# A graph-attention front: turned parts of eight graphs held in memory, value products moved behind them in the order of work

**Profile.** How to read it: one execution, slowest core, us unless ns; L and a number is a source line. 1 busy time by engine, 2 the same in 40 slices (tenths; PEclk the granted TensorE clock), 3 DMA queues, 4 the chain that set the end, 5 groups by cost and what they waited for, 6 DMA issues and landing times. The chain is left out here.

```text
span 961.9 us, 15541 instructions; the slowest of 8 cores (948.2 to 961.9 us)
## 1 busy us (share of the span) xinstructions
PE 866.0 (90%) x6000; PEld 526.3 (55%) x6000; DVE 790.8 (82%) x1216; ACT 678.8 (71%) x806; POOL 282.3 (29%) x144
## 2 busy tenths in 40 slices
PE   2899996782998999999999999999949999999998
PEld 2789995662443444444444444444425655766787
DVE  4677767998989999999998999999768846768852
ACT  3899992994986899898888888888454353353640
POOL 1111110000443444344344434344211031333420
PEclk9999998555899999999999999999968999999999
DMA  8488844567476688887889888777240002213001
GB/s 238 125 254 259 254 167 150 179 157 224 143 200 217 197 273 252 238 245 239 241 262 275 239 242 214 207 234 256 94 103 19 23 1 66 67 44 110 2 23 67
DMA packets 59610, 163.49 MB, mean 170 GB/s; under 512 B 5648, under 2 KB 28688, under 8 KB 55440
## 3 DMA queue, kind: packets, MB, share of 16 engines
q1 hardware_dynamic: 56944, 158.31, 52.9%
q0 software_dynamic: 2592, 4.20, 3.1%
HBM read 147.61 MB, written 19.07 MB: 173 GB/s over the span
## 5 line engine op out<-in xcount | busy, mean ns | idle before, releaser
L970 PE MATMUL c_p_u<-c_masked,wh 128*128 128x512 f32 x904 | 398.2, 598 | 7.7 <-DVE c_masked L1215 6.0
L970 PEld LDWEIGHTS c_p_u<-c_masked,wh 128*128 128x128 f32 x904 | 171.3, 191 | 213.9 <-issue 205.1
L919 POOL TENSOR_TENSOR c_acc<-c_acc,c_prob 128x1024 f32<-128x1024 f32 x48 | 134.4, 2801 | 195.1 <-ACT c_prob L1065 132.0
L1065 ACT ACTIVATE c_prob<-c_y,exp_bias,bend_sign 128x1024 f32<-128x1024 f32 x128 | 157.0, 1232 | 34.9 <-DVE c_masked L1215 21.3
L1215 DVE TENSOR_TENSOR c_masked<-c_prob,adjr 128x1024 f32<-128x1024 f32 x128 | 167.7, 1328 | 2.8 <-issue 1.6
L1202 DVE SCALAR_TENSOR_TENSOR c_y<-c_p_e,line_scale,c_y 128x1024 f32<-128x1024 f32 x127 | 156.2, 1263 | 5.6 <-ACT c_y L1047 5.0
L1047 ACT ACTIVATE c_y<-eb,relu_bias,relu_scale 128x1024 f32<-128x1024 f32 x125 | 152.4, 1232 | 1.6
L288 PE MATMUL a_pw<-a_wt_hi,d_adjt 128*128 128x256 f16 x512 | 89.7, 277 | 4.7 <-DVE d_adjt L198 2.5
L288 PE MATMUL a_pw<-a_wt_lo,d_adjt 128*128 128x256 f16 x256 | 71.0, 277 | 0.0
L919 POOL TENSOR_TENSOR c_acc<-c_prob 128x1024 f32<-128x1024 f32 x16 | 46.3, 2891 | 62.4 <-ACT c_prob L1065 62.4
L486 ACT ACTIVATE b_signs<-b_tb,ecol 128x1024 bf16<-128x1024 f32 x48 | 51.0, 1137 | 11.6 <-DMA b_tb<-tau_dram 10.9
(11 more groups left out here) (398 smaller groups left out, 1568.9 us busy)
## 6 DMA issues: line engine op xcount, KB each, us to landing
adjr<-in_adj_t SPq DMA_DIRECT2D x128, 512.0 KB, 8.0
wh_dram<-d_adjt SPq DMA_DIRECT2D x16, 1024.0 KB, 11.2
wh<-wh_dram SPq DMA_DIRECT2D x16, 1024.0 KB, 11.8
d_zx<-in_x SPq DMA_DIRECT2D x8, 1024.0 KB, 9.6
b_tb<-tau_dram SPq DMA_DIRECT2D x16, 512.0 KB, 4.8
eb<-e_dram SPq DMA_DIRECT2D x16, 512.0 KB, 7.2
adjr<-in_adj SPq DMA_DIRECT2D x16, 512.0 KB, 3.4
c_rinv_all<-z_dram SPq DMA_DIRECT2D x15, 512.0 KB, 5.9
```

The costliest lines, as they stand in the source:

```text
L919: e.tensor_tensor(acc[:, b % 2, :], first, prob[:, g % PR, :], ALU.add).then_inc(acc_done, 1)
L970: mm = e.matmul(p_u[:, o, half(h)], w, p, start=(t == 0 and n < 2), stop=(t == T - 1 and n >= len(terms) - 2), skip_group_check=True)
L1065: e.activation(prob[:, g % PR, :], y[:, g % YR, :], ACT.Exp, bias=shift[:, t, b:b + 1], scale=sg[:, t:t + 1]).then_inc(exp_done, 1)
```

**Old kernel.**

| | before |
|---|---|
| time, median of 3 runs | 962.69 us (961.68 to 965.49) |
| span of the profiled execution, core 0 (slowest of 8) | 961.9 us |
| spans of the cores | 948.2 to 961.9 us |
| PE busy | 866.0 us (90%) |
| DVE busy | 790.8 us (82%) |
| ACT busy | 678.8 us (71%) |
| POOL busy | 282.3 us (29%) |

**Computes.**

```python
# x (16, 1024, 256), adj (16, 1024, 1024), float32
h = maximum(_layernorm(x, axis=-1), 0.0)
Wh = einsum('bnf,of->bno', h, W)             # values of every node
ei = Wh @ a1; ej = Wh @ a2
att = ei[:, :, None] + ej[:, None, :]
att = _bn(att, g1, b1)                       # means over batch and rows: all graphs are needed
att = where(att >= 0, att, ALPHA * att)
att = _bn(att, g2, b2)
att = softmax(att, axis=2) * adj
h_prime = _bn(einsum('bij,bjo->bio', att, Wh), g3, b3)
x = x + elu(h_prime)
# layers 1 to 3 follow, each behind a LayerNorm and a ReLU
```

**Patch.** The turned parts of eight graphs are held (`HELD = 8`, was 2); the added buffers are ones that the attention stage uses later. The loops over graphs are replaced by one written-out order for each engine. Graph 0's products stay where they were; graphs 1 to 8 are turned with few or no products between, and products follow behind in turn, with 27 of the 64 pairs placed behind the last graph's `ef`: to the middle of graph 12 between the products of the chain, the rest between the counts of graphs 0 to 8, with their takes among the signs. Stores of graphs 10 to 15 are issued between the threshold loads. All normalised tiles stay on ScalarE, as before (`ON_POOL = 0`). The turned banks are now two of their own, and the products use two that belonged to the first logits. A half of `turn` waits for four tiles and not for eight.

```diff
+    homes = [rows16[:, 0:2], rows16[:, 2:4], in_half(flat(ahead["wh"][0])), in_half(flat(ahead["wh"][1])),
+             in_half(flat(early["own"][1])), rest16[:, 0:2], rest16[:, 2:4]]
+    hth = [in_half(ahead["eb"][0][:])[:, 0]] + [home[:, 0] for home in homes]
+    htl = [in_half(ahead["eb"][1][:])[:, 0]] + [home[:, 1] for home in homes]
+    HELD = len(hth)
...
+    def turn(e, b, k):
+        e.wait_ge(h_ready, b * ON_ACT + (T // 2 if k == 0 else ON_ACT))
...
+        after(e, htl_ready, (b - 1) * 2 + k + 1)
...
+    def turned_high(e, b, k):
+        e.wait_ge(h_turned, b * 2 + k + 1)
+        if b >= HELD and k == 0:
+            e.wait_ge(wh_done, (b - HELD + 1) * G)
+            e.wait_ge(ef_graphs, b - HELD + 1)
...
+    STORED_AT = {0: 10, 3: 11, 4: 12, 6: 13, 9: 14, 12: 15}
...
         e.dma_start(tau_dram, tau_rows[:]).then_inc(tau_stored, 16)
-        e.wait_ge(tau_stored, 16)
         for b in range(B):
             k = b % TAUS
+            if b in STORED_AT:
+                nodes["store_wh"](e, STORED_AT[b])
+            if b == 0:
+                e.wait_ge(tau_stored, 16)
...
+    # tensor
+            turn(e, 2, 0)
+            ef(e, 1)
+            turn(e, 2, 1)
+            turn(e, 3, 0)
+            ef(e, 2)
...
+            turn(e, 12, 0)
+            wh_pair(e, 4, 3)
+            ef(e, 11)
+            turn(e, 12, 1)
+            wh_pair(e, 5, 0)
...
+            ef(e, 15)
+            wh_pair(e, 8, 3)
+            wh_pair(e, 9, 0)
+            tables["sum_e"](e)
...
+            tables["turn_tau"](e)
...
+            wh_pair(e, 12, 3)
+            tables["count"](e, 0, {5: (13, 0)})
+            tables["count"](e, 1, {3: (13, 1)})
+            tables["count"](e, 2, {0: (13, 2), 5: (13, 3)})
...
+            tables["count"](e, 8, {3: (15, 3)})
...
+    # scalar
+            turned_high(e, 15, 1)
+            take(e, 7, 3)
+            take(e, 8, 0)
...
+            take(e, 12, 1)
+            tables["sign"](e, 0, {1: ((12, 2),), 4: ((12, 3),)})
+            tables["sign"](e, 1, {7: ((13, 0), (13, 1))})
...
+            tables["sign"](e, 8, {1: ((15, 2),), 7: ((15, 3),)})
```

More of the change, by code:

```diff
@@ L143, in wh_low, with load_x, load_weights @@
         e.tensor_tensor(parts[:, :, 1, :], whole, parts[:, :, 0, :], ALU.subtract).then_inc(low_done, 1)
[L145 to L156, removed]
+    def load_x(e, b):
+        if b >= XS:
+            e.wait_ge(h_ready, (b - XS + 1) * ON_ACT)
+            after(e, hp_ready, (b - XS + 1) * ON_POOL)
+        e.dma_start(xin[b % XS][:], x[b].rearrange("(t p) d -> p t d", p=P)).then_inc(x_loaded[b % XS], 16)
+    def load_weights(e):
         e.dma_start(wt32[:], wt.rearrange("(k p) o -> p k o", p=P)).then_inc(w_loaded, 16)
@@ L159, in sync, with store_wh, constants @@
         e.dma_start(a32[:], a12.rearrange("p (k c) -> p k c", c=2)).then_inc(w_loaded, 16)
[L160 to L171, removed]
+    def store_wh(e, b):
+        for g in (PLAIN[-1], LOW[-1]):
+            after_pair(e, b, g)
+        e.dma_start(wh_dram[b], wh[b % 2][:]).then_inc(wh_stored[b % 2], 16)
+    def constants(e):
         e.memset(ident[:], 0.0).then_inc(consts, 1)
@@ L180, in gpsimd @@
         e.wait_ge(consts, 5)
[L182 to L223, removed]
@@ new lines, in rstds, with pool_values @@
+    def rstds(e, b):
+        e.wait_ge(ln_var, b + 1)
+        after(e, h_ready, (b - 1) * ON_ACT)
+        after(e, hp_ready, (b - 1) * ON_POOL)
+        e.tensor_tensor(rstd[:, b % 2, :], ve[:], keep["minus_half"][:, 0:T], ALU.pow).then_inc(ln_rstd, 1)
+    def pool_values(e, b):
+        e.wait_ge(ln_shift, b + 1)
+        after(e, h_turned, b * 2)
+        for t in range(ON_ACT, T):
+            e.tensor_scalar(h[:, t, :], xin[b % XS][:, t, :], rstd[:, b % 2, t:t + 1], shift[:, b % 2, t:t + 1],
+                            ALU.mult, ALU.add).then_inc(hp_ready, 1)
@@ new lines, in shifts, with turned_low @@
+    def shifts(e, b):
+        e.wait_ge(ln_rstd, b + 1)
+        after(e, h_ready, (b - 1) * ON_ACT)
+        after(e, hp_ready, (b - 1) * ON_POOL)
+        e.scalar_tensor_tensor(shift[:, b % 2, :], sums[:], -0.5, rstd[:, b % 2, :],
+                               ALU.mult, ALU.mult).then_inc(ln_shift, 1)
+    def turned_low(e, b, k):
+        e.wait_ge(hth_ready, b * 2 + k + 1)
+        hi = hth[b % HELD][:, :, nodes(k)]
+        if k == 1 and ON_POOL:
+            e.scalar_tensor_tensor(htl[b % HELD][:, :, nodes(k)], turned[k][:], 0.0, hi, ALU.max, ALU.subtract).then_inc(htl_ready, 1)
+        else:
+            e.tensor_tensor(htl[b % HELD][:, :, nodes(k)], turned[k][:], hi, ALU.subtract).then_inc(htl_ready, 1)
@@ new lines, in stats, with stats_end, weight_parts @@
+    def stats(e, b):
+        e.wait_ge(x_loaded[b % XS], (b // XS + 1) * 16)
+        for t in range(T):
+            e.bn_stats(st[:, t, :], xin[b % XS][:, t, :]).then_inc(ln_stats, 1)
+    def stats_end(e, b):
+        after(e, ln_shift, b)
+        row_stats_end(e, b, T, D, st, small, sums, ve, (ln_stats, ln_small, ln_var))
+    def weight_parts(e):
+        e.wait_ge(w_loaded, 48)
+        split(e, wt_hi[:], wt_lo[:], wt32[:], (w_hi_done, 1), w_lo_done)
+        e.wait_ge(u_done, 1)
+        e.tensor_copy(u32[:], u_ps).then_inc(u_copied, 1)
+        e.wait_ge(u_copied, 1)
+        split(e, u_parts[:, :, 0:2], u_parts[:, :, 2:4], u32[:], (w_hi_done, 2), w_lo_done)
@@ L228, in vector @@
             e.tensor_tensor(col[:].rearrange("p t b -> p b t"), ef_ps[:, :, :, c], ef_low[:, :, :, c], ALU.add).then_inc(keep["ef_ready"], 1)
[L230 to L266, removed]
@@ L268, in tensor, with h_values @@
-    def tensor(e, tables_first):
+    def h_values(e, b, tiles):
+        if tiles[0] == 0:
+            e.wait_ge(ln_shift, b + 1)
+            after(e, h_turned, b * 2 - 1)
+        else:
+            after(e, h_turned, b * 2)
+        for t in tiles:
+            e.activation(h[:, t, :], xin[b % XS][:, t, :], ACT.Relu, bias=shift[:, b % 2, t:t + 1],
+                         scale=rstd[:, b % 2, t:t + 1]).then_inc(h_ready, 1)
+    def turned_high(e, b, k):
[3 more added lines that the diff above has]
+            e.wait_ge(ef_graphs, b - HELD + 1)
+        e.activation(hth[b % HELD][:, :, nodes(k)], turned[k][:], ACT.Relu if k == 1 and ON_POOL else ACT.Copy).then_inc(hth_ready, 1)
@@ new lines, in take, with banks_taken @@
+    def take(e, b, g):
+        e.wait_ge(wh_done, b * G + g + 1)
+        if g == 0 and b >= 2:
+            e.wait_ge(wh_stored[b % 2], (b // 2) * 16)
+        if g in PLAIN:
+            plain, whole = tiles_of(wh, b, g, False)
+            e.activation(plain, whole, ACT.Copy).then_inc(plain_done, 1)
+        if g in LOW:
+            parts, whole = tiles_of(whs if b else wh, b, g, True)
+            e.activation(parts[:, :, 0, :] if b else parts, whole, ACT.Copy).then_inc(high_done, 1)
+    def banks_taken(e):
+        e.wait_ge(low_done, B)
@@ L276, in tensor @@
         e.wait_ge(consts, 5)
[L278 to L306, removed]
@@ L332, in nodes_programs @@
-    return dict(sync=sync, gpsimd=gpsimd, vector=vector, scalar=scalar, tensor=tensor, last_low=last_low, taken=taken)
+    def turn(e, b, k):
+        e.wait_ge(h_ready, b * ON_ACT + (T // 2 if k == 0 else ON_ACT))
+        if k == 1:
+            after(e, hp_ready, (b + 1) * ON_POOL)
+        after(e, htl_ready, (b - 1) * 2 + k + 1)
+        for t in range(T // 2):
+            for d in range(KD):
+                mm = e.transpose(turned[k][:, d, t * P:(t + 1) * P], h[:, k * T // 2 + t, d * P:(d + 1) * P], ident[:])
+        mm.then_inc(h_turned, 1)
@@ new lines, in products, with ef @@
+    def products(e, dst, parts):
+        for n, (ht, part) in enumerate(parts):
+            mm = e.matmul(dst[:, 0:part.shape[-1]], ht, part, start=(n == 0), stop=(n == len(parts) - 1), skip_group_check=True)
+        return mm
+    def ef(e, b):
+        e.wait_ge(htl_ready, (b + 1) * 2)
+        e.wait_ge(w_lo_done, 2)
+        for t in range(T):
+            tile = slice(t * P, (t + 1) * P)
+            terms = [part for k in range(KD) for part in (
+                (hth[b % HELD][:, k, tile], u_parts[:, k, :]), (htl[b % HELD][:, k, tile], u_parts[:, k, 0:2]))]
+            mm = products(e, ef_ps[:, b, t, :], terms)
+        mm.then_inc(ef_graphs, 1)
@@ new lines, in wh_pair @@
+    def wh_pair(e, b, g):
+        e.wait_ge(htl_ready, (b + 1) * 2)
+        if b * G + g >= BANKS:
+            after_pair(e, *divmod(b * G + g - BANKS, G))
+        for t in (g, g + G):
+            hi, lo = (part[b % HELD][:, :, t * P:(t + 1) * P] for part in (hth, htl))
+            terms = [part for k in range(KD) for part in (
+                (hi[:, k, :], wt_hi[:, k, :]), (hi[:, k, :], wt_lo[:, k, :]), (lo[:, k, :], wt_hi[:, k, :]))]
+            mm = products(e, bank_of(b, g)[:, t // G, :], terms)
+        mm.then_inc(wh_done, 1)
@@ L477, in tensor, with sign, first_bends @@
```

(381 more changed lines are left out.)

144 lines of the change are left out of this document (88 added, 56 removed).

**Effect.** The kernel needs nearly the same time, 0.46% more.

| | before | after |
|---|---|---|
| time, median of 17 runs each | 963.55 us | 968.15 us |
| ratio after to before | | 1.0046 (1.0024 to 1.0067), slower by 0.46% |
| spans of the cores in the profiled execution | 948.2 to 961.9 us | 951.8 to 969.7 us |
| their mean | 954.0 us | 960.1 us |

What follows compares the result with a forecast made beforehand. It took TensorE and ScalarE as full in the node stage, VectorE as pacing the chain, VectorE and ScalarE as full in counting. -15 + 3 + 7 = -5 us, taken as -7 for closing stalls, gave 955.5 us, range 943 to 971.

Steps and rivals of the forecast that it cites:

- The node stage: Turning of the sixteen graphs: 26 fewer takes on full ScalarE ahead of the last turned graph, earlier half-turn; 15 us less.
- The chain: Threshold operations behind the columns: some 19 takes and 16 pairs fill idle engines, but order and store waits add 3 us.
- the store ahead of the first sign: In the chain: graph 10's store is issued only when thresholds are ready, before ScalarE's first comparison; part of the 3 us.
- The counting stage: Comparisons against thresholds: 14 pairs' takes at 0.5 us on a ScalarE without room add 7 us, none won back after graph 8.
- four low parts: On VectorE in the counting stage: four remainders of 0.418 us each were said to hide among the comparisons.
- The clock: TensorE's clock had to stay up through the chain, which it now spends multiplying, for the forecast gain to hold.
- the rival: Counting stage at half clock: 12 pairs of about 2.5 us make TensorE set the pace, about 974 us; slower overall 0.22.

**Why the prediction was wrong.**

The prediction saw the node stage, in which the sixteen graphs are turned, shorten by 15 us because ScalarE sheds 26 of its takes there (the written order gives 25; a pair is twelve products that form two tiles of values, a take is ScalarE's copy of them out of their bank), added 3 us for the chain of small operations that finds the thresholds and 7 for the counting stage, took 2 more off for stalls that might close, and came to 955.5 us. Measured: the columns came 5.6 us earlier, the chain up to the first sign grew by 5.9 us, the comparisons took 6.8 us more, and the kernel became slower by 0.46%.

**The node stage, forecast -15 us, measured -5.6 us: the step that failed, and the main cause of the outcome.** The amount of work moved was judged rightly, the order was not read. The prediction took every take that leaves ScalarE as time won, as if ScalarE stayed full throughout. But the change turns graphs 2 to 7 with hardly a product between and lets 31 pairs pile up behind them. In the first half ScalarE and VectorE are both nearly full (46.45 and 43.73 of 48 us, 5.9 us a graph), and the granted clock of the thinly used TensorE falls to 0.50; in the second TensorE is the fuller engine (50.18 of 54 us at full clock, 8.8 us a graph), and ScalarE, which waits for it and is busy for 45.93 of 54 us, loses 8.1 us. With the same 31 pairs spread two or three to a graph, and the order behind the columns left as it was, ScalarE was busy for 42.00 of 42 us from 84 to 126 us on every core, a graph took 6.9 us, and the attention columns came at 135.8 us: 16.2 us earlier than in the kernel before, 10.6 earlier than in the changed one. That turned the kernel from 0.46% slower into 0.26% faster (ratio 0.9974, 0.9949 to 0.9998). The same edit also moved the early stores of values and some of VectorE's work, and what part these and the lowered clock had beside the overfull second half was not separated. On four of the eight cores another 5 us were lost at the turn between the halves; one of these waited there for an input load (5.3 us) and a store of values (3.8 us), and the kernel's time is that of its slowest core.

The Trainium skill, page "Perfetto Trace Analysis", section "Optimization Strategy", says that interleaving may help where a kernel has regimes with different most-contended engines. The trace agrees: the change made two such regimes out of one, and the kernel in which they were interleaved had its columns 10.6 us earlier.

**The chain, forecast +3 us, measured +5.9 us to the first sign: mis-sized.** The prediction charged the stores and small waits. The term is TensorE's own throughput. Behind the last columns stand 29 of the 64 pairs, and not the 27 of the description: 17 in the chain, where the prediction counted 16, and 12 among the counts. ScalarE takes 15 of the 17 ahead of its first sign (a sign is a comparison on ScalarE); at 1.31 us a pair they are 19.6 us of products in TensorE's order, beside the small sums, and the chain with its handover had 16.6 us. So the sign waits for them: 22.5 us in every kernel that kept the 17 pairs whole, 19.2 us with ten of twelve products left out of each, where on most cores the sign then waited for a threshold load. Stores cut to an eighth let the first comparison start 2.3 us sooner and ended the counting at the same time; so the cause given for the 3 us, the store ahead of the first sign, did not set it as long as the pairs were whole. The small sums in TensorE's order, held up by the pairs, cost 2.3 us up to the thresholds, and 1.6 of them went with the products.

**The counting stage, forecast +7 us, measured +6.8 us: right in size, partly by luck, as its cause was only half right.** The prediction named ScalarE's takes, 14 at 0.5 us. With the takes cut to one column the comparisons took 1.5 us less, with the products cut to a sixth 0.9 us less, with pairs and takes both gone (in the kernel with evenly placed pairs) 3.7 us less. Takes and products each fill the stage when the other is relieved. The other 2.4 us remain with neither: between the first and the last comparison VectorE then waits 1.1 us for threshold loads and 0.4 us for TensorE in the mean, where it waited for nothing in the kernel before, and one low part with its wait takes 1.1 us on core 0. The prediction also let four low parts (remainders of taken values, formed on VectorE) hide there; but VectorE was busy for 53.08 of 53.10 us of this stage before, and they take 1.7 us of its time.

**The clock: the condition held, but for one core.** The prediction needed TensorE's clock to stay up through the chain and into the counting, and named 974 us for a half clock there. It stayed at 1.00 up to 186 us, some 14 to 21 us into the counting, on all eight cores, and 974 us did not come. On core 2 it fell to 0.50 by 198 us, with pairs still among the counts, and in the 6 us behind that TensorE was full and VectorE and ScalarE were busy for 3.22 and 3.06 us: this is what the rival describes, for one window on one core, the slowest of that execution. Elsewhere the clock fell where the prediction did not look, in the thin half of the node stage.

**What to carry to other kernels.**

When work is moved off a full engine, ask for each stretch, not for the stage, which engine is full afterwards: here one even stage became two uneven ones, and the engine that was relieved stood idle for another. Spread a backlog evenly as soon as its inputs exist, and put no more into a latency chain than its length divided by the piece: as an estimate, 16.6 us by 1.31 us holds 12 pairs, and not 17; no run tried 12. A stage that two engines fill is not shown to be bound by one until each was relieved alone and both together.

**What the runs showed of the hardware.**

The clock fell in a stretch where TensorE was busy for most of the time: in two windows of the changed kernel's first half, between 54 and 66 us, it was busy for 3.85 and 4.85 of 6 us with 48 and 49 small instructions, at a granted clock of 0.78 and 0.50 (0.50 is 1.2 GHz, 1.00 is 2.4), while the kernel with evenly spread pairs, 4.54 to 6.00 us busy in three windows between 78 and 102 us, had 1.00. In the counting stage the kernel before was at 0.50 with TensorE 5.13 of 6 us busy on counts of seven columns; with whole pairs among the counts it was at 1.00 up to 186 us on every core. Where the products of the chain had been cut to a sixth, the clock was 0.50 in the chain, still 0.50 from 162 to 168 us with TensorE full again, and 0.86 in the next 6 us.
